# The values' bias in a graph attention network: from a matmul for every tile to one row of the values

**Trace summary.** The page is one execution under the profiler, slowest core; times in us unless marked ns, Lnnn a source line. Parts: engine busy times, 40 slices in busy tenths (PEclk is TensorE's granted clock), DMA queues, the critical chain, the costliest instruction groups (busy, mean ns, idle before and its releaser), DMA issues.

```text
span 1886.0 us, 30946 instructions
## 1 busy us (share of the span) xinstructions
PE 1758.1 (93%) x11841; PEld 1505.9 (80%) x11841; DVE 1274.2 (68%) x2424; ACT 904.3 (48%) x1464; POOL 407.9 (22%) x525
## 2 busy tenths in 40 slices
PE   4765988999999999999999999999999999999898
PEld 3664767888888888888888888887878888888777
DVE  8999676755866466667755766767556567585744
ACT  9886443544543345455523544545325445453221
POOL 3223220000173200000652000004721000036201
PEclk9899999999999999999999999999999999999899
DMA  3040943422320133223210422422104223241121
GB/s 124 2 129 22 354 156 118 153 91 77 129 68 23 58 106 126 88 94 115 84 33 19 145 93 81 134 88 94 34 16 132 88 94 126 88 131 63 41 81 70
DMA packets 65903, 177.59 MB, mean 94 GB/s; under 512 B 6182, under 2 KB 24475, under 8 KB 65752
## 3 DMA queue, kind: packets, MB, share of 16 engines
q10 hardware_dynamic: 21600, 96.01, 15.2%
q1 hardware_dynamic: 44156, 79.61, 12.9%
HBM read 147.60 MB, written 23.39 MB: 91 GB/s over the span
## 4 chain that ended last, share of the span: by engine, by line
PE 76%; DVE 13%; issue 5%; ACT 2%; DMA 1%; DVEq 1%; SPq 1%; POOL 1%; POOLq 0%; ACTq 0%
PE ps L1498 66%; PE ps L1718 8%; DVE prob L1249 2%; DVE onehot L1053 2%; PE ps L1638 2%; DVE PT_lo L1265 1%; DVE CW L1086 1%; DVE CW L1088 1%; DVE CW L1084 1%; DVE CW L1092 1%; DVE Lr L1166 1%; ACT PT_hi L866 1%; DMA piece<-in_L_gnn_m_w_dram 1%; PE ps L1934 1%; DVEq L1076 1%
## 5 line engine op out<-in xcount | busy, mean ns | idle before, releaser
L866 ACT ACTIVATE PT_hi<-ps 128x512 fp32r<-128x512 f32 x400 | 238.6, 597 | 244.7 <-PE ps L1718 244.0
L1265 DVE TENSOR_TENSOR PT_lo<-ps,PT_hi 128x512 fp32r<-128x512 f32 x400 | 273.8, 686 | 49.0 <-ACT PT_hi L866 41.3
L848 ACT ACTIVATE prob<-prob,nmax 128x1250 f32<-128x1250 f32 x160 | 214.0, 1337 | 151.6 <-DVE nmax L1249 151.6
L1718 PE MATMUL ps<-ident,prob 128*128 128x128 f32 x1600 | 248.3, 278 | 13.3 <-DVE PT_lo L1265 12.9
L1249 DVE CUSTOM_DVE_ANT_0 prob<-ps,Lr 128x1250 f32<-128x1250 f32 x160 | 232.3, 1452 | 33.0 <-PE ps L1498 31.4
L1718 PEld LDWEIGHTS ps<-ident,prob 128*128 128x128 f32 x1600 | 181.6, 140 | 80.6 <-DVE PT_lo L1265 60.1
L1498 PE MATMUL ps<-PT_hi,v_hi 128*128 128x256 f32 x800 | 228.4, 285 | 6.2 <-DVE PT_lo L1265 6.2
L1498 PE MATMUL ps<-PT_lo,v_hi 128*128 128x256 f32 x800 | 226.1, 283 | 0.0
L1498 PE MATMUL ps<-PT_hi,v_lo 128*128 128x256 f32 x800 | 225.9, 282 | 0.0
L1498 PE MATMUL ps<-yT,wqk_hi 128*128 128x512 f32 (+1 forms) x768 | 213.0, 364 | 1.9 <-DVE k_lo L1228 1.9
L1498 PE MATMUL ps<-k_hi,q_hi 128*128 128x512 f32 (+2 forms) x480 | 192.3, 401 | 0.6
(11 more groups left out here) (200 smaller groups left out, 3709.1 us busy)
## 6 DMA issues: line engine op xcount, KB each, us to landing
Lr<-l_table ACTq DMA_DIRECT2D x150, 625.0 KB, 3.8
Lr<-l_table SPq DMA_DIRECT2D x14, 625.0 KB, 5.0
piece<-in_L_gnn_m_w_dram SPq DMA_DIRECT2D x32, 256.0 KB, 2.7
w_table<-CW SPq DMA_DIRECT2D x5, 1250.0 KB, 12.1
l_table<-CW SPq DMA_DIRECT2D x10, 625.0 KB, 11.7
l_table<-Lr SPq DMA_DIRECT2D x10, 625.0 KB, 3.8
prob<-w_table SPq DMA_DIRECT2D x10, 625.0 KB, 3.9
x<-in_x_dram SPq DMA_DIRECT2D x2, 2304.0 KB
```

What stands on the lines that cost most here:

```text
L848: act.activation(buf, buf, ACT.Exp, bias=nmax[:, i % 4:i % 4 + 1], scale=-1.0, accum_out=rsum[:, i % 4:i % 4 + 1]).then_inc(S["exped"], 1)
L866: act.activation(o, i, ACT.Copy).then_inc(S["pt_hi"], 1)
L1265: dve.tensor_tensor(lo, i, hi.bitcast(F32), ALU.subtract).then_inc(S["pt_split"], 1)
L1718: m = pe.transpose(bank(5 + n % 2, at * P, (at + 1) * P), prob[:, (NT * h + 2 * g + j) % 3, d * P:(d + 1) * P], ident[:])
```

**Timings so far.**

- time, median of 3 (lowest to highest): 1889.81 us (1889.56 to 1890.45)
- the profiled execution's own time: 1889.3 us
- its span in the profile: 1886.0 us
- TensorE matmuls, busy: 1758.1 us (93%), 11841
- VectorE, busy: 1274.2 us (68%)
- ScalarE, busy: 904.3 us (48%)
- GpSimd, busy: 407.9 us (22%)
- the chain that ended last: PE 76%, DVE 13%, issue 5%, ACT 2%

**Computes.**

```python
def _sparse_attention(x, src, dst, wq, bq, wk, bk, wv, bv, wo, bo):
    q = (x @ wq + bq).reshape(N, H, Dh) * Dh ** (-0.5)
    k = (x @ wk + bk).reshape(N, H, Dh)
    v = (x @ wv + bv).reshape(N, H, Dh)
    scores = jnp.einsum('ehd,ehd->eh', q[src], k[dst])
    smax = jax.ops.segment_max(scores, src, num_segments=N)
    ex = jnp.exp(scores - smax[src])
    denom = jax.ops.segment_sum(ex, src, num_segments=N)
    attn = ex / denom[src]
    out = jax.ops.segment_sum(attn[:, :, None] * v[dst], src, num_segments=N)
    return out.reshape(N, D) @ wo + bo
```

**Modification.** The values of nine tiles are computed without their bias; their first product starts the accumulation. The last tile keeps a bias matmul, whose left operand is a new constant `bv_row` with ones only in the column of node 1250, one past the last: there the values' row is the bias itself. ScalarE writes each row sum of the exponentials not into `rsum` but into column 1250 of the probabilities, where the product with the values multiplies it with that row; the reciprocal reads it there. Columns 1250 to 1279 of `cstack` become zero instead of holding conditions and ones, so that the other rows of padding are zero. GpSimd does four small fills more in the setup.

```diff
+        bv_row = sb("bv_row", [STACK, P], BF16)
-        rsum = sb("rsum", [P, 4], F32)
...
+            for i, (rows, value) in enumerate(((bv_row[:], 0.0), (cstack[0:SLOTS * C16, N:NP], 0.0), (cstack[SLOTS * C16:STACK, N:NP], 0.0),
+                                               (bv_row[SLOTS * C16:STACK, LAST:LAST + 1], 1.0))):
+                pool.wait_ge(iota_set, 13 + i)
+                pool.memset(rows, value).then_inc(iota_set, 1)
+            pool.wait_ge(iota_set, 17)
...
-                for b, lo, hi in ((6, 0, 8 * P), (7, 8 * P, NP)):
+                for b, lo, hi in ((6, 0, 8 * P), (7, 8 * P, N)):
...
                     act.activation(buf, buf, ACT.Exp, bias=nmax[:, i % 4:i % 4 + 1], scale=-1.0,
-                                   accum_out=rsum[:, i % 4:i % 4 + 1]).then_inc(S["exped"], 1)
+                                   accum_out=prob[:, i % 3, N:N + 1]).then_inc(S["exped"], 1)
...
-                    dve.reciprocal(rinv[:, r], rsum[:, r]).then_inc(S["inverted"], 1)
+                    dve.reciprocal(rinv[:, r], prob[:, i % 3, N:N + 1]).then_inc(S["inverted"], 1)
...
             pe.wait_ge(cstack_set, 2)
+            pe.wait_ge(iota_set, 17)
...
                     o = bank(job_bank(f"v{t}"))
-                    mm(o, cstack[:, nt(t)], stacks[:, BV, :], True, False)
+                    if t == NT - 1:
+                        mm(o, bv_row[:], stacks[:, BV, :], True, False)
                     for k in range(KT):
-                        m = mm3(o, yT[:, t, 0, k, :], yT[:, t, 1, k, :], wv_hi[:, k, :], wv_lo[:, k, :], False, k == KT - 1)
+                        m = mm3(o, yT[:, t, 0, k, :], yT[:, t, 1, k, :], wv_hi[:, k, :], wv_lo[:, k, :], k == 0 and t < NT - 1, k == KT - 1)
```

**After the run.** Run time stayed within half a per cent, down by 0.44%.

| | before | after |
|---|---|---|
| time, median of 5 | 1890.04 us (1889.56 to 1892.30) | 1881.34 us (1879.32 to 1883.80) |
| the profiled execution's own time | 1889.3 us | 1883.8 us |
| its span | 1886.0 us | 1882.0 us |
| TensorE matmuls, busy | 1758.1 us, 11841 | 1753.8 us, 11805 |

The ratio of the times is 0.9956, with an interval from 0.9944 to 0.9968: 8.3 us faster, between 6.0 and 10.6 (the two medians by themselves are 8.70 us apart). In later executions the kernel before had a lower median, 1888.80 us over 21 of them. The profiled execution of after was the longest of its five; the spans of the five were 1882.0, 1877.5, 1879.7, 1879.5 and 1878.1 us, median 1879.5.

A forecast was written before the change was run, and what follows sets the result against it. TensorE was taken to set the time around the change in three layers of four. 5.6 us from those three and 0.7 us from the first sum to 6.3 us, with nothing given back: 1883.5 us, range 1881.4 to 1886.6 us.

The forecast's parts named there:

- A bias matmul worth 0.235 us behind a matmul, 0.17 us behind transposes: Nine value tiles a layer: five removed matmuls of the first kind, four of the second; 1.9 us a layer.
- The chain of waits that the prediction read: Second layer's stretch with the values: the chain holds nothing but TensorE's matmuls and transposes.
- the first layer's 1.9 us: First layer's value tiles: 0.7 us of the 1.9 us counted as gain, the rest absorbed by VectorE's chain.
- VectorE's chain: First layer: table rows Lr, masking, value and key remainders; only about 38% of that stretch is TensorE's matmuls.
- Nothing else in the change counts: Row sum's address, reciprocal, padding columns, GpSimd's four setup fills: nothing comes back in a place that counts.
- The range: Whole kernel: 1881.4 to 1886.6 us around 1883.5 us; faster by over 0.2% given 0.86.
- The strongest way to the other side: Head loop starts: VectorE's splits and masks set the order, nearly all given back, new waits cost more; 1891 us.

**Why the prediction was right in its direction, and where its sum was off.**

The kernel became 8.3 us faster (6.0 to 10.6; 1881.34 us against 1890.04 us). The main cause is the 27 bias matmuls that TensorE no longer does in layers two to four, where the chain of waits is its alone: with only the matmuls taken out the stretch with the MLP and the values became 5.3 us shorter over the three layers, and the kernel 5.5 us faster (ratio 0.9971, 0.9962 to 0.9980). A further 1.5 us came from a source that the prediction excluded: the new tile shifted the buffers behind it by 224 bytes. The first layer gave next to nothing: the stretch from its first copied value tile to the third exponential took 61.99 us before, and 61.74 to 65.56 us in the four profiles of kernels without its nine bias matmuls.

- **A bias matmul worth 0.235 us behind a matmul, 0.17 us behind transposes; 5.6 us in three layers.** The forecast took a bias matmul's price from the distance between the starts of its neighbours. The mechanism and the unit prices were right: a value job behind transposes went from 3.38 to 3.20 us, one behind a matmul from 2.98 to 2.75 us. The three layers gave 4.9 us in the profile after (429.07 to 424.14 us) and 5.2 to 5.5 us in the four other kernels without the matmuls, so up to 0.2 us a layer below the count. Some 0.2 us a layer was given back at the tenth tile, in all five of them (and some value jobs gained a little more than was counted): in the second layer of the kernel after, the last of the scores ahead of it starts at 646.36 us and its own first matmul at 646.67 us; before, they were 646.01 and 646.14 us. The tile needs the PSUM bank of the ninth, which VectorE's remainder frees at 646.53 us; that operation stands behind a masking, an exponential and ScalarE's copy of the tile, and so the ninth tile's gain was mostly waited away. The chain of waits that the prediction read ended at 640 us, ahead of this place.
- **Of the first layer's 1.9 us, 0.7 us stays.** It was nearer to nothing. With the bias matmuls put back in the first layer alone, the median span was 6.4 us below the kernel before, and the full change's was 6.5 us below (1886.0, one span, to 1879.5 us); by the times the two kernels are 1.5 us apart (ratios 0.9964 and 0.9956), with intervals that overlap. The giving back has a mechanism that the prediction named only in general, as VectorE's chain. In the profiled execution TensorE handed VectorE its work 2.2 us earlier, into the time of GpSimd's additions of bo: an operation of 0.81 us took 1.77 us, one of 0.16 us took 1.03 us. TensorE's wait for the ninth tile's remainder grew from 1.0 to 3.2 us, and after it the granted clock was 0.50, the level of 1.2 GHz, so that the tenth tile took 5.50 us instead of 2.96 us. With eight matmuls put into that wait the clock stayed at 1.00, 2.4 GHz, and the tile took 2.94 us; the stretch from the first copied value tile to the third exponential was then 62.00 us, against 61.99 us before, still without a gain. How far the collision goes is in part chance. Of the 2.2 us, 1.0 us was there when the layer's first value tile was copied, mostly because that tile's matmuls had run at a granted clock of 0.50 in the profile of the kernel before and of 1.00 in the one after; with no bias matmul removed and only the buffers moved, the wait was 2.2 us; with the changed instructions and the buffers at their old addresses it was 0.46 us. In the median the filled kernel took 1880.32 us (ratio 0.9955) against a ratio of 0.9956 without the fill, so the fall of the clock at this place is likely not in every execution.
- **Nothing else in the change counts; the row sum only goes to another address.** This step failed, to the kernel's advantage. It put the rest of the change at nothing and looked only at instructions. The bias tile of 256 bytes, less what the dropped row sums freed, moved every buffer from the first weight pieces to the probabilities up by 224 bytes, and the heads of the four layers (each from the layer's third exponential to its last) took 986.1 us instead of 987.6 us. At the new addresses with every bias matmul kept the heads took 986.2 us; with the buffers moved and nothing else changed, 986.6 us; with the whole change but the old addresses, 987.8 us, and then the kernel was only 5.3 us faster (ratio 0.9972). TensorE's matmuls, added up from start to start over these stretches, show where it lies. In the three profiles at old addresses the projection's matmuls take 111.97 to 112.03 us and the scores' 277.87 to 278.07 us; in the four at new addresses with the row sum in the probabilities 111.40 to 111.50 and 277.00 to 277.12 us. Those of the transposes, of the products with the values and of the queries and keys, and the pauses above 0.6 us, agree within 0.15 us each. So the gain is in the pace of two kinds of matmul and not in waits for other engines. Which buffer does it, and why, is open.
- **The range.** It ended at 1881.4 us, and the time is 0.06 us under it. The sum was 6.3 us; without the addresses the changed instructions gave 5.3 us. The rest of the distance to 8.3 us is the 1.5 us of the addresses, time outside the span, and noise: the executions of the kernel before whose spans are known spent 1.8 to 4.0 us outside it (2.1 us in the median), those of the changed kernel 1.8 us, and in 21 later executions the kernel before took 1888.80 us in the median, 1.2 us less than in the five it was compared with. Nothing was tried that explains this last part. That the miss was only some 2 us is partly luck, as errors of both signs met: the 1.5 us of the addresses were left out, and 0.7 us for the first layer and up to 0.6 us at the tenth tiles were counted that did not stay.
- **The strongest way to the other side**, that VectorE sets the order behind the values and all is given back, happened in full in the first layer alone, and to 0.2 us of 1.9 us at the tenth tile of the others. From 560 to 640 us, in the second layer, the chain is TensorE's before and after.

The Trainium skill, "SBUF — State Buffer", section "SBUF: two separate sides", says that VectorE and GpSimd share one pair of ports as an exclusive lock, held for a whole instruction, and that TensorE and ScalarE never wait on anyone. The operations stretched under GpSimd's additions (0.81 to 1.77 us, 0.16 to 1.03 us) agree with the first. By the second, the 1.5 us that moved buffers brought TensorE's matmuls are not a contention with another engine for SBUF; no run here tells what they are.

**What to carry to other kernels.**

Price a removed matmul by the distance from start to start in the place where it stands, multiply only over stretches whose chain holds nothing but that engine, and look in each for the next job that waits for a buffer freed by another engine: the last gain ahead of it can be waited away, as 0.2 us a layer were here. Where an engine gets ahead, ask what other engine's work its successors will now run under; a wait grown from 1.0 to 3.2 us cost a further 2.6 us through the clock. Before a longer wait in one profile is put down to a change, look whether it also comes where the change is left out: 2.2 us of it did here. A change that allocates a tile also moves all that lie behind it: to compare two variants to 0.1%, keep the addresses equal with an unused tile, or measure the shift alone.

**What the runs showed of the hardware that was not expected.**

- A shift of SBUF buffers by 224 bytes, with no instruction changed, made four layers' heads 1.05 us shorter (987.62 to 986.57 us), and the same instructions at two sets of addresses differed by 1.6 us (987.76 and 986.12 us). The three profiles at old addresses lie within 0.27 us of each other, the four at new ones with the row sum in the probabilities within 0.10 us.
- Ahead of the first layer's tenth value tile TensorE waited 3.18 and 3.19 us in two of eight profiles (the changed kernel, and only the matmuls out), and the granted clock was 0.50 for the tile; after waits of 0.46 to 2.20 us at the same place it was 1.00 in the other six. The length of the wait alone does not tell: with the changed instructions at old addresses the clock was 0.50 from 233.2 to 236.4 us, behind a wait of only 2.16 us earlier in the layer, and a wait of 1.94 us at that place in the kernel before was followed by 1.00. The Trainium skill, "TensorE: Matmul & The Clock Gate", section "What's actually happening", has the throttled clock as the default that activity releases; the filled wait, with 1.00 behind it, agrees.
